# Half-chunk windows of 80 records, two streams a bucket, and attention values in the gather stage of a graph kernel

**Profile.** The page is one execution under the profiler, slowest core; times in us unless marked ns, Lnnn a source line. Parts: engine busy times, 40 slices in busy tenths (PEclk is TensorE's granted clock), DMA queues, the critical chain, the costliest instruction groups (busy, mean ns, idle before and its releaser), DMA issues. The chain is left out here.

```text
span 3933.9 us, 50887 instructions
## 1 busy us (share of the span) xinstructions
PE 1406.8 (36%) x9509; PEld 1037.0 (26%) x9510; DVE 1467.9 (37%) x2594; ACT 503.1 (13%) x968; POOL 1656.8 (42%) x1776
## 2 busy tenths in 40 slices
PE   6999912323223142222313223241322323123232
PEld 4666611212112131211212212131211212112122
DVE  8999932323233242323323322232322323223241
ACT  5666600000000000000000000000000000000000
POOL 3344354353444535344452444435344353534432
PEclk9999956656556565556656656565666656566566
DMA  4222211111111101111110111101111111111111
GB/s 143 111 120 120 110 40 35 26 40 26 36 33 31 38 25 38 28 36 32 30 39 24 37 32 33 36 26 39 27 35 34 29 39 26 38 29 33 37 28 21
DMA packets 87624, 171.17 MB, mean 44 GB/s; under 512 B 34650, under 2 KB 55490, under 8 KB 80919
## 3 DMA queue, kind: packets, MB, share of 16 engines
q0 software_dynamic: 51008, 102.56, 10.2%
q1 hardware_dynamic: 29714, 64.50, 4.4%
q10 hardware_dynamic: 6624, 1.76, 0.2%
HBM read 112.09 MB, written 56.57 MB: 43 GB/s over the span
## 5 line engine op out<-in xcount | busy, mean ns | idle before, releaser
L455 POOL DMA_INDIRECT arena<-Z_messages,IDX x1544 | 1460.3, 946 | 1894.5 <-DVE IDX L686 1438.5
L1205 PE MATMUL bank<-arena 128*128 128x128 f32 x3528 | 506.2, 316 | 641.7 <-DMA arena<-Z_messages 641.0
L1205 PEld LDWEIGHTS bank<-arena 128*128 128x128 f32 x3528 | 497.1, 231 | 653.6 <-DMA arena<-Z_messages 567.9
L647 DVE CAST RI<-bank 128x36 int32<-128x36 f32 x49 | 9.6, 195 | 1486.0 <-PE bank L1152 998.3
L1152 PE MATMUL bank<-identf,RL 36*128 36x36 f32 x49 | 14.2, 290 | 1520.7 <-DMA RL<-bucket_streams 1255.1
L984 ACT COPY pay_all<-bank 128x1024 bf16<-128x1024 bf16 x147 | 108.0, 807 | 3110.1 <-issue 3080.0
L1152 PEld LDWEIGHTS bank<-identf,RL 36*128 36x128 f32 x49 | 8.7, 178 | 1540.6 <-issue 1540.6
L735 DVE TENSOR_TENSOR arena<-stage,bank 128x512 f32<-128x512 bf16 x441 | 268.3, 681 | 0.2 <-PE bank L1192 0.2
L673 DVE TENSOR_TENSOR stage<-bank,NLF 128x4608 bf16<-128x4608 f32 x49 | 242.4, 4948 | 0.0
L1192 PE MATMUL bank<-pay_all 128*128 128x256 bf16 x882 | 148.5, 301 | 165.9 <-DVE arena L735 123.6
L418 POOL DMA_INDIRECT bucket_streams<-REC,IDXW x50 | 88.7, 1774 | 269.5 <-ACT REC L924 135.0
(11 more groups left out here) (171 smaller groups left out, 2083.3 us busy)
## 6 DMA issues: line engine op xcount, KB each, us to landing
arena<-Z_messages SPq DMA_DIRECT2D x3136, 0.5 KB
arena<-Z_messages ACTq DMA_DIRECT2D x3136, 0.5 KB
Z_messages<-stage SPq DMA_DIRECT2D x48, 1024.0 KB, 3.8
arena<-Z_messages,IDX POOLq DMA_INDIRECT x1544
X<-in_x SPq DMA_DIRECT2D x4, 768.0 KB, 13.8
out<-O SPq DMA_DIRECT2D x48, 64.0 KB
arena<-in_L_gnn_bases_w SPq DMA_DIRECT2D x1, 1024.0 KB, 16.2
bucket_streams<-arena SPq DMA_DIRECT2D x1, 882.0 KB
```

Source lines behind the costliest of these rows:

```text
L455: g.indirect_dma_start(Gbuf[par][:, k, :], None, Z, bass.IndirectOffsetOnAxis(IDX[par][:, k:k + 1], 0))\
L1205: mm = t_.matmul(bank[2][:, 0:EMB], OW[:, k, :], Gbuf[par][:, k, :], start=(k == 0), stop=(k == G - 1))
```

**Timings so far.**

| | before |
|---|---|
| median of 3 runs | 3967.45 us |
| profiled execution | 3935.64 us |
| span of its trace | 3933.9 us |
| stretch 60 to 480 us (sort): VectorE / TensorE / ScalarE / GpSimd busy | 415.33 / 399.14 / 256.95 / 166.25 us of 420 |
| stretch 560 to 3920 us (gather): VectorE / TensorE / ScalarE / GpSimd busy | 976.30 / 947.83 / 203.83 / 1430.01 us of 3360 |

**Computes.**

```python
h = relu(layernorm(x))
dots = sum((h[src] @ tokeys.T) * relations[rel] * (h[src] @ toqueries.T), axis=1) / 128
values = exp(dots)
fr = src + n * rel
values = values / segment_sum(values, fr)[fr]
output = segment_sum(values[:, None] * h[dst], fr)      # (16, n, 128)
weights = einsum('rb,bij->rij', comps, bases_w)
out = x + relu(einsum('rij,rnj->ni', weights, output))
```

**Patch.**

- Sort: the 32 columns of a chunk are split in two halves with a stream and a position counter each, and a window holds 80 records of a bucket and half instead of 128 of a bucket and chunk. The top of the sum tree is gone, a second fold halves the row that is reduced, and the doubled rank is written by ScalarE (`pair_ranks`) instead of VectorE, one step before the one-hot of the ranks is made. GpSimd scatters 100 windows of 80 records a chunk in place of 49 of 128.
- Gather: SyncE copies the second stream of bucket b + 2 behind the end of the first in DRAM (`join_halves`), before it issues tile 0 of bucket b; the records are loaded when the copy has landed.
- Tile 0 is issued as 68 rows by SyncE and 60 by ScalarE.
- Keys, queries and V of block b + 1 are made in the gather stage, next to the other work of bucket b; the product is VectorE's instead of GpSimd's.

```diff
-    WIN = 128
+    WIN = 80
...
+    NS = 2 * NBP
+    HC = TC // 2
...
+        SPLIT = 68
+        def eights(lo, hi):
+            return [(p, min(8, hi - p)) for p in range(lo, hi, 8)]
...
+                def join_halves(b):
+                    end = sp.value_load(ROWI[0:1, bass.ds(b + 3 * NB + 1, 1)], min_val=0, max_val=NB * STRIDE + BCAP)
+                    sp.dma_start(flat[:, bass.ds(end, BCAP)], flat[:, bass.ds((b + NBP) * STRIDE, BCAP)]).then_inc(s["join"], 16)
                 def load_records(b, par):
+                    sp.wait_ge(s["join"], b * 16 + 16)
+                    sp.sem_inc(s["sp_go"], 1)
                     if dyn(b) or b >= 2:
                         sp.wait_ge(s["rl_t"], b - 1)
+                        sp.sem_inc(s["sp_go"], 1)
                     sp.dma_start(RL[par][:, :], stream[bass.ds(b * (STRIDE // P), G), :]).then_inc(rl[par], 16)
...
+                    for p, n in eights(0, SPLIT):
...
+                            FIRST[par][:, 1, p:p + n], engines=[mybir.EngineType.SP], min_val=0, max_val=ZROWS - 1,
...
                     if dyn(b) or b + 1 < NB:
                         load_records(b + 1, 1 - par)
+                    if dyn(b) or b + 2 < NB:
+                        join_halves(b + 2)
                     first_tile(b, par)
...
-            def ranks(i, par):
+            def fold_again(i):
                 dve.wait_ge(s["fold"], i + 1)
+                v.tensor_tensor(M[:, :, 36:48], M[:, :, 24:36], M[:, :, 36:48], ALU.add).then_inc(s["half"], 1)
...
+            def ranks(i):
+                dve.wait_ge(s["half"], i + 1)
                 if dyn(i) or i >= 1:
-                    dve.wait_ge(s["ohs"], i)
+                    dve.wait_ge(s["rk"], i)
                 with nc.allow_low_precision("whole numbers"):
-                    v.tensor_reduce(RK16[:], M[:, :, 24:NBP], AX.X, ALU.add).then_inc(s["m_sum"], 1)
-                dve.wait_ge(s["m_sum"], i + 1)
-                v.tensor_copy(RK2[:], RK16[:].unsqueeze(2).broadcast_to([EP, TC, 2])).then_inc(s["rk"], 1)
+                    v.tensor_reduce(RK16[:], M[:, :, 36:NBP], AX.X, ALU.add).then_inc(s["m_sum"], 1)
...
+            def rank_onehot(i, par):
                 dve.wait_ge(s["rk"], i + 1)
...
             def step(i, par):
                 ahead = dyn(i) or i + 1 < NCH
+                if ahead:
+                    bucket_onehot(i + 1, 1 - par)
+                if dyn(i) or 1 <= i <= NCH:
+                    rank_onehot(i - 1, 1 - par)
                 if dyn(i) or i < NCH:
-                    if ahead:
-                        bucket_onehot(i + 1, 1 - par)
                     payload(i, par, 0)
                     if ahead:
-                        tree_level(i + 1, 1 - par, 1)
+                        bucket_pairs(i + 1, 1 - par)
                     payload(i, par, 1)
                     if ahead:
-                        tree_level(i + 1, 1 - par, 2)
+                        tree_level(i + 1, 1 - par, 1)
                     own_prefix(i, par)
                     if ahead:
-                        tree_level(i + 1, 1 - par, 3)
+                        tree_level(i + 1, 1 - par, 2)
                     fold(i)
                     if ahead:
-                        tree_level(i + 1, 1 - par, 4)
-                    ranks(i, par)
+                        tree_level(i + 1, 1 - par, 3)
+                    fold_again(i)
+                    ranks(i)
...
+            def value_normalise(b):
+                if dyn(b) or b >= 1:
+                    dve.wait_ge(s["nth"], b)
+                v.tensor_scalar(H[:], X[:, bass.ds(b, 1), :].rearrange("p a i -> p (a i)"), rstd[:, bass.ds(b, 1)],
+                                shift[:, bass.ds(b, 1)], ALU.mult, ALU.add).then_inc(s["nh"], 1)
...
+            def value_relu(b):
+                dve.wait_ge(s["nth"], b + 1)
+                if dyn(b) or b >= 1:
+                    dve.wait_ge(s["nkq"], b)
+                v.tensor_scalar(HT[0][:], NHT, 0.0, None, ALU.max).then_inc(s["nht"], 1)
...
+            def value_product(b):
+                dve.wait_ge(s["nkq"], b + 1)
+                if dyn(b) or b >= 1:
+                    dve.wait_ge(s["npr"], b)
+                v.tensor_copy(SO[:, 0:P], NKQ[:, P:2 * P]).then_inc(s["nq"], 1)
+                dve.wait_ge(s["nq"], b + 1)
+                if dyn(b) or b >= 1:
+                    dve.wait_ge(s["nv"], b)
+                v.tensor_tensor(PR[0][:], NKQ[:, 0:P], SO[:, 0:P], ALU.mult).then_inc(s["npr"], 1)
             with dve.If(bad < 1):
                 def records(b):
...
                         dve.wait_ge(s["cs"], b)
+                    dve.wait_ge(s["v"], b + 1)
...
+                        value_normalise(b + 1)
                         records(b + 1)
+                        value_relu(b + 1)
                     if dyn(b) or b < NB:
                         own_counts(b)
+                    if dyn(b) or b + 1 < NB:
+                        value_product(b + 1)
+                    if dyn(b) or b < NB:
                         weights(b, par)
                     if dyn(b) or b + 1 < NB:
...
+            def pair_ranks(i):
+                act.wait_ge(s["m_sum"], i + 1)
+                if dyn(i) or i >= 1:
+                    act.wait_ge(s["ohs"], i)
+                a.copy(RK2[:], RK16[:].unsqueeze(2).broadcast_to([EP, TC, 2])).then_inc(s["rk"], 1)
...
+            def value_exp(b):
+                act.wait_ge(s["nv"], b + 1)
+                a.activation(V[:, bass.ds(b, 1), :].rearrange("p a r -> p (a r)"), bank[2][:, P:P + R], ACT.Exp,
+                             scale=1.0 / EMB).then_inc(s["v"], 1)
...
                     if dyn(b) or b + 1 < NB:
+                        value_exp(b + 1)
...
+                    pe.wait_ge(s["rec_sb"], i - 1)
                 for t in range(TC):
-                    mm = t_.matmul(bank[2][:, 0:2 * NBP], OHS[par][:, t, :],
+                    h = t // HC
+                    mm = t_.matmul(DM[:, h * NS:(h + 1) * NS], OHS[par][:, t, :],
                                    PAY[par][:, t, :, :].rearrange("p x b -> p (x b)"),
-                                   start=(t == 0), stop=(t == TC - 1))
+                                   start=(t % HC == 0), stop=(t % HC == HC - 1))
                 mm.then_inc(s["d_mm"], 1)
...
-            def keys_queries(i, par):
+            def messages(i, par):
                 pe.wait_ge(s["ht"], i + 1)
-                t_.matmul(bank[6][:, 0:P], KQT[:, 0, :], HT[par][:], start=True, stop=True)
-                t_.matmul(bank[6][:, P:2 * P], KQT[:, 1, :], HT[par][:], start=True, stop=True)\
-                    .then_inc(s["so_mm"], 1)
...
+            def value_turn(b, free):
+                pe.wait_ge(s["nh"], b + 1)
+                if dyn(b) or b >= 1:
+                    pe.wait_ge(s["v"], b)
+                if free is not None:
+                    pe.wait_ge(s["o"], free)
+                t_.transpose(NHT, H[:], identf[:]).then_inc(s["nth"], 1)
...
+            def value_keys(b):
+                pe.wait_ge(s["nht"], b + 1)
+                t_.matmul(NKQ[:, 0:P], KQT[:, 0, :], HT[0][:], start=True, stop=True)
+                t_.matmul(NKQ[:, P:2 * P], KQT[:, 1, :], HT[0][:], start=True, stop=True).then_inc(s["nkq"], 1)
...
+            def value_dots(b):
+                pe.wait_ge(s["npr"], b + 1)
+                t_.matmul(NV, PR[0][:], relT[:], start=True, stop=True).then_inc(s["nv"], 1)
...
                     if dyn(b) or b + 1 < NB:
                         turn_records(b + 1, 1 - par, rl_total)
+                        value_turn(b + 1, b - 1 if dyn(b) or b >= 2 else None)
                     if dyn(b) or b < NB:
                         tables(b, par)
+                    if dyn(b) or b + 1 < NB:
+                        value_keys(b + 1)
+                    if dyn(b) or b < NB:
                         sum_counts(b)
+                    if dyn(b) or b + 1 < NB:
+                        value_dots(b + 1)
                     if dyn(b) or b >= 1:
                         aggregate(b - 1, 1 - par, row_total)
                     if dyn(b) or b < NB:
                         lookups(b)
```

More of the change, by code:

```diff
@@ L63, in program @@
     stream = nc.dram_tensor("bucket_streams", (NREC // P, P), F32, kind="Internal").ap()
+    flat = stream.rearrange("(o a) p -> o (a p)", o=1)
+    by_window = stream.rearrange("a p -> (a p)").rearrange("(a w) -> a w", w=WIN)
     with ExitStack() as ctx:
@@ L85, in program @@
         OHS = [stage[0:EP, 4096 + p * 2048:4096 + (p + 1) * 2048].bitcast(F16)
-               .rearrange("p (t s) -> p t s", s=WIN) for p in range(2)]
+               [:, 0:TC * WIN].rearrange("p (t s) -> p t s", s=WIN) for p in range(2)]
         OHN = [stage[:, p * G * 64:(p + 1) * G * 64].bitcast(BF16).rearrange("p (k n) -> p k n", k=G) for p in range(2)]
@@ L125, in program @@
         OHB = [sb(f"OHB{p}", [EP, TC, NBP], F16) for p in range(2)]
-        TREE = [sb(f"TREE{p}", [EP, TC - 1, NBP], F16) for p in range(2)]
```

(126 more changed lines are left out.)

31 lines of the change are left out of this document (16 added, 15 removed).

**Effect.** Change in run time: +4.9%.

The changed kernel took 4162.46 us (median of 8 runs, 4159.99 to 4165.14) against 3967.8 us for the kernel before in the same sitting (8 runs, 3959.89 to 3981.99): a ratio of 1.0487, 95% interval 1.0471 to 1.0502, or 195 us slower. The kernel before differs from sitting to sitting (3967.8, 4002.4 and 3963.5 us in the three of this study), so runs are compared by their ratio to the kernel before of the same sitting. The profiled execution of the kernel before, 3935.6 us, was also faster than its timed runs, while that of the changed kernel, 4163.8 us, was not; differences taken between the two traces alone are therefore some 30 us too large.

A forecast was written before the change was run, and what follows sets the result against it. VectorE was taken to bound the sort and SyncE's instruction stream the gather: 3967 - 55 + 160 (3.3 us over 49 buckets) is about 4070 us, lowered to 4050 us for absorbed copy; range 3880 to 4115 us, eight times in ten.

The forecast's parts named there:

- the price of the copy: Gather stage, SyncE: register load, wait and DMA with two computed addresses, 0.7 to 2 us, say 1.2 us a bucket.
- SyncE sets the pace of the gather stage: Gather stage: SyncE's stream waits for nobody, 67.8 us between starts; ScalarE trails it, so rows taken off ScalarE become waiting.
- ScalarE, which ends last, sets the pace: Gather-stage rival: four fewer ScalarE rows save 2 us a bucket, 100 us; about 3835 us in all; faster given 0.36.
- Four rows cost 2.1 us a bucket: Gather stage: four rows moved from ScalarE to SyncE at 0.51 us each lengthen SyncE's stream about 2.1 us a bucket.
- SyncE may absorb some of the copy in gaps at its loop's end: Gather stage: existing gaps at SyncE's loop end may hide part of the join, lowering about 4070 us to 4050 us.
- The sort saves 55 us: Sort stage, VectorE: narrower one-hot of the ranks saves 43 us, other reductions 10 to 20 us; 55 us taken off.
- The value work falls beside the row issues and does not change the period: Gather stage: key, query and value work shifts the trailing engines by a microsecond or two, leaving the period unchanged.

The follow-up runs named there:

- the split alone: The kernel before with tile 0 issued as 68 rows by SyncE and 60 by ScalarE, nothing else changed: 4130.4 us, ratio 1.0314.

**Why the prediction was right in direction and too small.**

The main cause of the 195 us is SyncE's instruction stream in the gather stage, which issues a part of each bucket's first tile row by row and had no wait left in it already. The change put four more rows and one DRAM copy a bucket into it. In the kernel before, the four rows alone (68 rows by SyncE and 60 by ScalarE) cost 3.1%, about 126 us; the copy alone, with nobody reading it, 2.7%, about 106 us; both together 5.7%, about 227 us. The changed sort stage gives 40 us back in the traces, and 227 - 40 is 187 us of the 195 measured, within the intervals. With the copy issued by GpSimd and the rows at 64 and 64 the changed kernel took 0.9976 of the time before. The step of the prediction that failed is the price of the copy, 1.2 us a bucket where the runs showed 2.0 to 2.2 us.

The Trainium skill (Perfetto Trace Analysis, section "DMA Instruction — HWDGE (DVE, Sync)") says that a sequencer is free for its next instruction only once the descriptors are made and its semaphore increments are done, and that the movement of the data by the DMA engines is not in the profile. The traces agree in that rows of 0.5 KB keep SyncE's stream for 0.51 us each, away from GpSimd's gathers, while the DMA engines were busy for 12% of the changed kernel's gather stage.

Point by point:

- *SyncE sets the pace of the gather stage; rows moved to it lengthen every bucket, rows taken off ScalarE turn into waiting.* Right for the changed kernel: SyncE has no wait there, and ScalarE's waits for VectorE's table, which hangs on records that SyncE loads, went from 14 of the buckets to all 46, and from 38.5 to 267.0 us. For the kernel before it was too strong, and read from one stretch: the wait of 4.31 us at 2087.21 us is one of those 14. There the two streams were level. ScalarE's 64 rows and the 4.3 us between them filled the mean period of 69.3 us, and its last row came 12 to 44 us after SyncE's; SyncE did not wait in its loop either, but its stretches of 64 rows took anything from 38.7 to 71.4 us. What holds it to the same mean period was not shown. So "ScalarE, which ends last, sets the pace", the prediction's strongest other way, fits the kernel before just as well. It failed on the change: with the split alone SyncE's 68 rows and the gap behind them took 73.5 us, and ScalarE's 60 rows still took 64.2 us, against 65.0 us for 64. That the direction came out right was in part luck, since the prediction had not seen how level the two streams were.
- *Four rows cost 2.1 us a bucket.* Near: in the kernel before with the copy added, 64 rows took 67.3 us and 68 rows 69.3 us, so 2.0 us. By time the split alone cost 2.6 us a bucket, and undoing it in the changed kernel brought 2.3 us.
- *The copy costs about 1.2 us a bucket.* This is the term that was mis-sized most. The gap between stretches grew from 3.6 us to 5.6 us with the copy, 2.0 us a bucket, and by time the copy alone cost 2.2 us. One more DMA from a register is not only its issue, 0.65 us in the timeline: from the record load to the first row SyncE took 3.4 us with the copy between them and 1.4 us without. The register load, the two addresses and the wait instruction are in that time; their shares were not measured. For the copy to land SyncE waited only twice in the changed kernel, 2.9 us in all.
- *SyncE may absorb some of the copy in gaps at its loop's end.* Wrong: SyncE has no wait there in which a copy could hide, and the costs of split and copy added to within 0.1% of the time. Without this discount the sum as written was already 4070 us.
- *The sort saves 55 us.* It saved 40. The narrower one-hot gave 40.0 us, near the 43 forecast, and VectorE's other operations got some 35 us shorter, more than the 10 to 20 forecast; but 37.1 us went into new waits, as the doubled rank now comes from ScalarE.
- *The value work falls beside the row issues and does not change the period.* Right where SyncE sets the pace: without it the changed kernel took 1.0458 of the time before, against 1.0487 with it, and the intervals overlap. What it would cost where the two streams are level was not tried.

Put in order: 3968 - 40 + 126 + 106 is 4160 us, against 4162 measured. Of the 112 us by which the forecast of 4050 us fell short, the copy is about 47 us (106 us against 1.2 us times 49), the four rows 23, the discount 20 and the sort 15; the range stopped at 4115 us because all four erred on the same side.

**What to carry to other kernels.**

An engine that issues DMAs does not count as busy for it, so a stream of small register-addressed DMAs can set the pace while its busy row is empty: take the period between two starts of the same stretch, over many buckets and not one, and see who ever waits for whom. Before work is given to a queue, look at which stream has idle time of its own kind; here the same copy cost 2.2% as one more item of SyncE's stream and hid in a 31 us pause of GpSimd's. Here two streams were level: what was added to one was paid in full, and what was taken off the other bought nothing.

**What the runs showed of the hardware.**

SyncE issues far more slowly while GpSimd issues its gathers. DMA issues of the changed kernel in three stretches of one bucket, before, during and after GpSimd's 32 gathers (2011.4 to 2026.7, 2032 to 2071.8 and 2071.8 to 2081.8 us):

```profile
arena<-Z_messages SPq DMA_DIRECT2D x30, 0.5 KB
```

```profile
arena<-Z_messages,IDX POOLq DMA_INDIRECT x32
arena<-Z_messages SPq DMA_DIRECT2D x17, 0.5 KB
```

```profile
arena<-Z_messages SPq DMA_DIRECT2D x11, 0.5 KB
```

That is 0.51 us a row ahead of the gathers, 2.3 us in them and 0.9 us in the 10 us behind them. It holds for more than the rows: in the changed kernel with 64 and 64 rows one pause of SyncE fell into GpSimd's gathers, and another did not. Timelines of GpSimd (the first and a late gather of that bucket), of SyncE in it, and of SyncE in a later bucket outside:

```profile
1999.45 0.94 POOL L474 DMA_INDIRECT arena<-Z_messages,IDX  x1 [35.95 <-DVE IDX L748]
...
2038.16 0.94 POOL L474 DMA_INDIRECT arena<-Z_messages,IDX  x1 [0.30 <-issue]
```

```profile
2019.37 0.00 SPq L346 DMA_DIRECT2D out<-O  x1
2029.17 0.70 SPq L318 DMA_DIRECT2D RL<-bucket_streams  x1
2040.10 0.71 SPq L310 DMA_DIRECT2D bucket_streams<-bucket_streams  x1
2045.04 2.85 SPq L332 DMA_DIRECT2D arena<-Z_messages  x8
```

```profile
2185.13 0.01 SPq L346 DMA_DIRECT2D out<-O  x1
2186.07 0.33 SPq L318 DMA_DIRECT2D RL<-bucket_streams  x1
2187.89 0.61 SPq L310 DMA_DIRECT2D bucket_streams<-bucket_streams  x1
2189.41 2.75 SPq L332 DMA_DIRECT2D arena<-Z_messages  x7
```

The same store, load and copy up to the first row took 25.7 us inside and 4.3 us outside. Inside the gathers the recorded starts themselves hold to a few us only: TensorE turned the records of the load at 2029.17 us from 2026.72 us on, before the load's recorded start:

```profile
2026.72 0.29 PE L1256 MATMUL bank<-identf,RL 36*128 36x36 f32 x1 [23.85 <-DMA RL<-bucket_streams]
```

So the time of SyncE's stream depends on where GpSimd's gathers fall in it. In the kernel before, the length of a stretch of 64 rows rises with the time for which gathers run during it (correlation 0.97 over 40 buckets): the three shortest, 38.7 to 39.6 us, had 10 to 12 us of gathers, and the three longest, 68.5 to 71.4 us, had 39 to 43 us. The period from start to start ranged there from 50.9 to 83.4 us around its mean of 69.2 us. What the two share was not tried.

The Trainium skill (DMA: Bandwidth & Descriptors, section "Issuing engines are not separate DMA queues") says that starting DMAs on several engines saves only the sequencers' time, usually small beside the DMA. Here, with rows of 0.5 KB, that time is what the gather stage is made of; the measurement decides.
